# A selective scan whose odd states get their input product from TensorE

## The diff under test

- In odd states the product of `du` and B is made by TensorE. `du` is turned (tokens on partitions, 64 at a time) once for each pair and kept in SBUF; GpSimd makes 64 x 64 diagonals of B from a turned B, two tiles of 128 x 1024 for each pair; `spread_product` multiplies the two in 32 matmuls of 64 x 64 x 64 into PSUM. Even states keep the VectorE product and their scan is cut in two halves, one for each sequence, so that PSUM banks come free one by one: TensorE's product waits for the first half scan, the odd state's scan for TensorE's product.
- The convolution of pair 1 is made by TensorE as four shifted matmuls for each half, with weights folded by GpSimd; before, ScalarE made the first tap and VectorE the other three.
- The last state of each pair is weighed by VectorE out of PSUM, not by GpSimd from the copy.
- ScalarE makes the first two attention items' shifted inputs and copies x for pair 1; the tables of the attention are loaded and made earlier; the call orders of all engines are new, and the loop over the items begins at another point of its cycle.

```diff
-        dbu = ctx.enter_context(nc.psum_tensor("dbu", [128, HALVES, TOK], FP32))
-        high_banks = [ctx.enter_context(nc.psum_tensor(f"bank{i}", [128, 512], FP32)) for i in range(4, 8)]
-        psum = low_banks + [dbu[:, k, :] for k in range(HALVES)] + high_banks
+        dbu = ctx.enter_context(nc.psum_tensor("dbu", [128, 4, TOK], FP32))
+        high_banks = [ctx.enter_context(nc.psum_tensor(f"bank{i}", [128, 512], FP32)) for i in range(6, 8)]
+        psum = low_banks + [dbu[:, k, :] for k in range(4)] + high_banks
...
+        duT = [cv.rearrange("p k b s -> p k (b s)"),
+               w_conv.rearrange("p c k -> p (c k)").rearrange("p (k n) -> p k n", k=HALVES)]
+
+        dA = [esb(f"dA{i}", [128, 2, HALVES, SEQ]) for i in range(2)]
+        hst = [esb(f"hst{i}", [128, 2, HALVES, SEQ]) for i in range(RING)]
         cs = [esb(f"cs{i}", [128, TOK]) for i in range(2)]
...
+        def row_bank(n):
+
+            return psum[2 if n // 2 % 2 else 4]
+
+        def product_banks(n):
+
+            low = (n // 2 + n) % 2
+            return dbu[:, low:low + 2, :]
+
+        def weighed_before(g):
+
+            return g - g // STATE
...
+            def spread_b(f, q):
+
+                pool.wait_ge(bt_done, f + 1)
+                if f == 0:
+                    pool.wait_ge(diag_done, 1)
+                    if q:
+                        pool.wait_ge(s_mod, 3)
+                after(pool, made_done, f * (4 * q + 4))
+                pool.tensor_tensor(diag[q][:, :, :], diag_mask[:, :].unsqueeze(1).broadcast_to([128, 16, 64]),
+                                   bt[:, 4 * q:4 * q + 4, :].rearrange("p n t -> p (n t)").unsqueeze(2)
+                                   .broadcast_to([128, 16, 64]), ALU.mult).then_inc(diag_done, 1)
+
...
+            def fold_taps():
+
+                pool.wait_ge(s_wqkv, ALL_TABLES)
+                pool.wait_ge(s_win, 16)
+                pool.tensor_tensor(w_conv[:, :, :], w_conv[:, :, :],
+                                   w_in[:, 0:INNER].unsqueeze(2).broadcast_to([128, INNER, TAPS]),
+                                   ALU.mult).then_inc(taps_done, 1)
+
...
-                tile = hst[n % RING][:, :, :]
-                pool.tensor_tensor(tile, tile, cs[n % 2][:, :].unsqueeze(1).broadcast_to([128, HALVES, TOK]),
+                pool.wait_ge(cs_done, weighed_before(g) + 1)
+                tile = hst[n % RING][:, :, :, :]
+                pool.tensor_tensor(tile, tile, seqs(cs[weighed_before(g) % 2][:, :]).unsqueeze(2).broadcast_to([128, 2, HALVES, SEQ]),
...
+                    if f:
+                        act.wait_ge(u_done[1], f * 2 + k + 1)
+                        act.activation(us[f][:, k, :], head_banks(f, h)[k][:, :], ACT.Silu,
+                                       bias=conv_b[:, k:k + 1]).then_inc(us_done[1], 1)
+                        continue
+                    act.wait_ge(cv_done[h][k], TAPS - 1)
...
+            def keep_du(f, k):
+
+                act.wait_ge(duT_made, 2 * f + k + 1)
+                act.activation(duT[f][:, k, :], psum[k][:, :], ACT.Copy).then_inc(duT_done, 1)
...
+            def shift_first(e):
+
+                act.wait_ge(s_set_pool, 7)
+                act.wait_ge(xf_done, 1)
+                hi, x = hT[e % 2][0], rows_of(xf, e)
+                act.activation(hi[0:64, :], x[0:64, :], ACT.Copy)
+                act.activation(hi[64:128, 1:SEQ], x[64:128, 0:SEQ - 1], ACT.Copy).then_inc(ht_done, 1)
...
-                dve.wait_ge(bcB_done, g + 1)
+                dve.wait_ge(bcB_done, g // 2 + 1)
                 after(dve, scan_done, g)
-                dve.tensor_tensor(dbu[:, :, :], du[pair][:, :, :],
-                                  bB[:, :].unsqueeze(1).broadcast_to([128, HALVES, TOK]),
+                dve.tensor_tensor(product_banks(n).rearrange("p b (k s) -> p k b s", k=HALVES),
+                                  du[pair][:, :, :].rearrange("p k (b s) -> p k b s", b=2),
+                                  seqs(row_bank(n)[:, :]).unsqueeze(1).broadcast_to([128, HALVES, 2, SEQ]),
                                   ALU.mult).then_inc(dBu_done, 1)
 
-            def scan(pair, n):
+            def scan_half(pair, n, later):
 
                 g = pair * STATE + n
-                dve.wait_ge(dBu_done, g + 1)
+                b = later if n // 2 % 2 else 1 - later
+                dve.wait_ge(dBu_done, g // 2 + 1)
                 dve.wait_ge(dA_done, g + 1)
                 after(dve, y_done, g + 1 - RING)
-                dve.tensor_tensor_scan(hst[n % RING][:, :, :].rearrange("p k s -> p (k s)"),
-                                       dA[n % 2][:, :, :, :].rearrange("p k b s -> p (k b s)"),
-                                       dbu[:, :, :].rearrange("p k s -> p (k s)"),
-                                       0.0, ALU.mult, ALU.add).then_inc(scan_done, 1)
+                dve.tensor_tensor_scan(hst[n % RING][:, b, :, :].rearrange("p k s -> p (k s)"),
+                                       dA[n % 2][:, b, :, :].rearrange("p k s -> p (k s)"),
+                                       product_banks(n)[:, b, :], 0.0, ALU.mult, ALU.add
+                                       ).then_inc((half_done, scan_done)[later], 1)
+
+            def scan(pair, n):
+
+                g = pair * STATE + n
+                dve.wait_ge(made_done, g // 2 + 1)
+                dve.wait_ge(dA_done, g + 1)
+                after(dve, y_done, g + 1 - RING)
+                dve.tensor_tensor_scan(hst[n % RING][:, :, :, :].rearrange("p b k s -> p (b k s)"),
+                                       dA[n % 2][:, :, :, :].rearrange("p b k s -> p (b k s)"),
+                                       product_banks(n).rearrange("p b s -> p (b s)"), 0.0, ALU.mult, ALU.add).then_inc(scan_done, 1)
+
+            def weigh_last(pair):
+
+                dve.wait_ge(bcC_done, pair * STATE + STATE)
+                dve.wait_ge(scan_done, pair * STATE + STATE)
+                tile = hst[(STATE - 1) % RING][:, :, :, :]
+                dve.tensor_tensor(tile, tile, seqs(bC[:, :]).unsqueeze(2).broadcast_to([128, 2, HALVES, SEQ]),
+                                  ALU.mult).then_inc(last_weighed, 1)
...
+            def conv_u(k, back):
+
+                if back == 0:
+
+                    pe.wait_ge(taps_done, 1)
+                    pe.wait_ge(h_done[1], 2)
+                tap = TAPS - 1 - back
+                last = pe.matmul(seqs(head_banks(1, 1)[k][:, :])[:, :, back:], w_conv[:, k * 128:(k + 1) * 128, tap],
+                                 seqs(h_mod[:, :])[:, :, 0:SEQ - back], start=(back == 0), stop=(back == TAPS - 1),
+                                 skip_group_check=True)
+                if back == TAPS - 1:
+                    last.then_inc(u_done[1], 1)
+
...
-                after(pe, dBu_done, g)
-                pe.matmul(bB[:, :], sel[:, n, :], parts[pair][:, :], start=True,
+                    pe.wait_ge(sel_done, 3)
+                after(pe, scan_done, g - 1)
+                pe.matmul(row_bank(n)[:, :], sel[:, n // 2, :], parts[pair][:, :], start=True,
...
+            def turn_du(f, k):
+
+                pe.wait_ge(du_done[1], f + 1)
+                if f == 0:
+                    pe.wait_ge(du_done[0], 1)
+                for t in range(4):
+                    for b in range(2):
+                        at = b * SEQ + t * 64
+                        last = pe.matmul(psum[k][64 * b:64 * b + 64, t * 128:(t + 1) * 128],
+                                         du[f][:, k, at:at + 64], ident[:, :], start=True, stop=True)
+                last.then_inc(duT_made, 1)
+
+            def spread_product(pair, n):
+
+                g = pair * STATE + n
+                if n == 1:
+                    pe.wait_ge(duT_done, 2 * pair + 2)
+                if n % 8 == 1:
+                    pe.wait_ge(diag_done, 2 * pair + n // 8 + 2)
+                pe.wait_ge(half_done, g // 2 + 1)
+                made = product_banks(n)
+                for t in range(4):
+                    for k in range(HALVES):
+                        for m in range(2):
+                            for b in range(2):
+                                rows = slice(64 * b, 64 * b + 64)
+                                last = pe.matmul(made[64 * m:64 * m + 64, b, k * SEQ + t * 64:k * SEQ + (t + 1) * 64],
+                                                 duT[pair][rows, k, t * 128 + 64 * m:t * 128 + 64 * m + 64],
+                                                 diag[n // 8][rows, n % 8 // 2 * 4 + t, :], start=True, stop=True)
+                last.then_inc(made_done, 1)
...
-                pe.wait_ge(hc_done, pair * STATE + n + 1)
+                if n == STATE - 1:
+                    pe.wait_ge(last_weighed, pair + 1)
+                else:
+                    pe.wait_ge(hc_done, weighed_before(pair * STATE + n) + 1)
                 for k in range(HALVES):
-                    last = pe.matmul(yp[k][:, :], ident[:, :], hst[n % RING][:, k, :],
```

(156 more changed lines are left out.)

538 lines of the change are left out of this document (287 added, 251 removed).

## What the kernel has to compute

```python
u = conv(u, conv_w) + conv_b; u = silu(u)          # 4 taps, depthwise
delta_r, Bm, Cm = split(u @ W_x, [64, 80])
delta = softplus(delta_r @ W_dt + b_dt)
deltaA   = exp(delta[:, :, :, None] * A)           # (b, token, 256, 16)
deltaB_u = delta[..., None] * Bm[:, :, None, :] * u[..., None]
h = dA_t * h + dBu_t;  y_t = (h * c_t).sum(-1)     # along the tokens
y = (y + u * D) * silu(res);  out = y @ W_out
```

## The kernel as it stood

| | |
|---|---|
| median of 3 runs | 371.35 us (370.82 to 371.49) |
| the profiled execution, its own time | 371.21 us |
| its span in the profile (slowest core; others from 366.2) | 369.4 us |
| busy: PE, DVE, ACT, POOL | 316.0, 299.8, 258.1, 197.4 us |

### Profiler output for the unedited kernel

How to read it: one execution, slowest core, us unless ns; L and a number is a source line. 1 busy time by engine, 2 the same in 40 slices (tenths; PEclk the granted TensorE clock), 3 DMA queues, 4 the chain that set the end, 5 groups by cost and what they waited for, 6 DMA issues and landing times. The chain is left out here.

```text
span 369.4 us, 6067 instructions; the slowest of 8 cores (366.2 to 369.4 us)
## 1 busy us (share of the span) xinstructions
PE 316.0 (86%) x1945; PEld 213.9 (58%) x1945; DVE 299.8 (81%) x504; ACT 258.1 (70%) x513; POOL 197.4 (53%) x237
## 2 busy tenths in 40 slices
PE   7978693997849796497869999999999999997965
PEld 6755241434314332153548788887888888886844
DVE  1767999899898999978788979979798897975612
ACT  1756593899664447232858798997979889796733
POOL 2103975578869989647673744545475453640000
PEclk9996799899887989989989999999999999999986
DMA  7780000000000000000000000000000000000000
GB/s 135 205 229 1 1 0 1 0 0 2 0 0 0 0 2 2 0 0 0 0 2 0 4 2 2 0 3 1 2 2 3 0 3 3 15 2 17 0 14 17
DMA packets 10335, 6.16 MB, mean 17 GB/s; under 512 B 4817, under 2 KB 9407, under 8 KB 10303
## 3 DMA queue, kind: packets, MB, share of 16 engines
q1 hardware_dynamic: 9863, 5.57, 6.0%
q0 software_dynamic: 144, 0.07, 0.3%
q10 hardware_dynamic: 296, 0.13, 0.1%
HBM read 5.31 MB, written 0.52 MB: 16 GB/s over the span
## 5 line engine op out<-in xcount | busy, mean ns | idle before, releaser
L494 POOL TENSOR_TENSOR hst<-hst,cs 128x1024 f32<-128x1024 f32 x32 | 75.3, 2357 | 34.2 <-DVE hst L1184 30.1
L1184 DVE TENSOR_TENSOR_SCAN hst<-dA,dbu 128x1024 f32<-128x1024 f32 x32 | 73.2, 2286 | 3.9 <-ACT dA L669 2.9
L1726 PE MATMUL bank<-hst,ident 128*128 128x512 f32 x128 | 66.2, 647 | 3.2 <-DVE z L1204 3.0
L861 ACT ACTIVATE pr<-bank,nb,rn 128x128 f32<-128x128 f32 x128 | 48.4, 468 | 3.9 <-DVE nb L1297 2.7
L1733 PE MATMUL bank<-wqkv,hT 128*128 128x512 f32 x144 | 49.1, 452 | 1.2 <-DVE rot_b L1270 1.2
L669 ACT ACTIVATE dA<-delta,a_neg 128x510 f32<-128x510 f32 x64 | 42.3, 710 | 5.9 <-DVE hst L1184 4.3
L530 POOL TENSOR_TENSOR rot_a<-rot_a,rot_b 128x512 f32<-128x512 f32 x32 | 40.8, 1279 | 7.5 <-DVE rot_b L1270 6.6
L1726 PEld LDWEIGHTS bank<-hst,ident 128*128 128x128 f32 x128 | 26.3, 208 | 30.8 <-issue 24.0
L678 ACT ACTIVATE cs<-bank 128x512 f32<-128x512 f32 x32 | 18.9, 590 | 34.1 <-PE bank L1704 18.1
L1174 DVE TENSOR_TENSOR dbu<-du,bank 128x1024 f32<-128x1024 f32 x32 | 39.3, 1227 | 4.3 <-PE bank L1696 1.6
L1696 PE MATMUL bank<-parts,sel 96*128 96x512 bf16 x32 | 13.8, 430 | 27.5 <-DVE dbu L1174 27.5
(11 more groups left out here) (185 smaller groups left out, 688.4 us busy)
## 6 DMA issues: line engine op xcount, KB each, us to landing
wqkv_whole<-in_wqkv SPq DMA_DIRECT2D x2, 768.0 KB, 6.6
w_whole<-in_w SPq DMA_DIRECT2D x2, 341.0 KB
wo<-in_wo SPq DMA_DIRECT2D x1, 512.0 KB
out<-so SPq DMA_DIRECT2D x4, 128.0 KB, 1.8
xin<-in_x SPq DMA_DIRECT2D x2, 128.0 KB, 3.2
w_in<-in_W_in SPq DMA_DIRECT2D x1, 256.0 KB, 5.9
wmod<-in_wmod SPq DMA_DIRECT2D x1, 256.0 KB, 4.6
xin<-in_x SPq DMA_DIRECT2D x1, 256.0 KB, 9.1
```

Source lines behind the costliest of these rows:

```text
L494: pool.tensor_tensor(tile, tile, cs[n % 2][:, :].unsqueeze(1).broadcast_to([128, HALVES, TOK]), ALU.mult).then_inc(hc_done, 1)
L861: last = act.activation(pr[hp][:, k, :], sc[hp][:, k * 128:(k + 1) * 128], ACT.Exp, scale=rn[e % 2][t][:, h:h + 1], bias=nb[hp][:, k:k + 1])
L1184: dve.tensor_tensor_scan(hst[n % RING][:, :, :].rearrange("p k s -> p (k s)"), dA[n % 2][:, :, :, :].rearrange("p k b s -> p (k b s)"), db ...
L1726: last = pe.matmul(yp[k][:, :], ident[:, :], hst[n % RING][:, k, :], start=(n == 0), stop=(n == STATE - 1))
```

## Expected

VectorE was taken to set the scan's pace. The product exchange nearly cancels; the convolution's 4.4 us, shifts' about 3 us and about 2 us from last weighings and new order sum to about 9 us: 362 us, range 353 to 372.

## Measured

Faster: a run takes 6.0% less time than it did.

The changed kernel takes 349.1 us against 371.35 us: the ratio is 0.9404 (0.9388 to 0.942), so it is 22 us faster, more than the 9 us forecast and below the forecast range. The profiled execution has a span of 347.2 us on its slowest core.

What follows compares the result with a forecast made beforehand.

Steps and rivals of the forecast that it cites:

- the price of TensorE's product: Scan, odd states: 16 TensorE products of 32 small matmuls, 64 records each, about 2.0 us for one, 32 us in all.
- the exchange: Scan: moving every second product to TensorE nearly cancels, about 7.0 us per pair of states against 7.03.
- VectorE sets the pace in the scan: Selective scan: VectorE busy 19.37 of 20 us from 120 to 140 us; about 20 us less VectorE work after the change.
- The wait for TensorE: Scan: only the second half scan, about 1.15 us, hides the product; VectorE waits about 1.1 us per pair of states.
- queue delays: Scan: VectorE waits more where TensorE is still in a reduction of 1.88 us; about 0.2 us more per pair.
- The convolution, counted as 4.4 us: Second convolution: six VectorE steps of about 0.74 us go, 4.4 us, which stays as gain.
- Last weighings, shifts and the new order, counted as 5 us with the shifts: Shifts that ScalarE takes gain about 3 us; last weighings and the new order gain about 2 us.
- The way to the slower side: Scan: TensorE becomes the limit, its queue order delays scans 0.8 us per pair, 13 us, giving 375 us; chance of slower 0.19.

## Looking back

### Why the prediction was wrong

The prediction called the direction and the place right and the size wrong: it forecast 362 us (353 to 372), and the kernel takes 349.1 us against 371.35 us. The main cause of the gain is that the odd states' product is taken from VectorE and costs TensorE only 1.16 us each: with this product alone put back on VectorE, all else changed, the kernel took 366.2 us, 16.6 us more (up to 4.5 us of them may be an order of calls that was written for the other case).

**The step that failed: the price of TensorE's product.** The prediction took it as about 2.0 us, from an attention stage where 32 records of 64x64 matmuls with 128 columns took 1.10 us, scaled by the number of records (64). The records of the new product have 64 columns, and they took 1.16 us for 64: 18 ns each against 34 ns. The time went with the columns that are streamed (32 x 128 = 64 x 64 = 4,096), not with the count. With the small matmuls issued twice a product took 2.24 us and the kernel 368.8 us, and VectorE waited 28.9 us for the products in place of 9.8 us. At that price the exchange is worth nothing (366.2 us without it), which is what the prediction said of 2.0 us: its balance was right for the price that it put in. With 1.16 us in its own sum, 16 x 0.84 = 13.4 us less, it would have given 348.6 us; that this is so close is partly luck, since other terms were off in both directions.

A full 128x128 tile took 1.88 us for four records of 512 columns, 0.92 ns a column. At that rate the product's 64 records one after the other would be an estimated 3.8 us; it took 1.16 us, so the quarters of the array worked side by side. The Trainium skill, "TensorEngine Tiling (Array Packing)", section Key Properties, says that tiles operate independently and can load weights and multiply in parallel. The trace agrees with that.

Scaling by columns has a floor. In 128x64 tiles of the changed kernel 32 records of 65 columns took 1.15 us, and 16 records of 128 columns 1.09 us, but 32 records of only 8 columns still took 1.10 us (TensorE's timeline: start, duration in us, tile, shape of what is streamed):

```profile
66.14 1.10 PE L1879 MATMUL bank<-w_x,us 128*64 128x8 f32 x32
91.38 1.09 PE L1892 MATMUL bank<-ident,du 128*64 128x128 f32 x16
178.60 1.15 PE L2086 MATMUL bank<-vs,pT 128*64 128x65 f32 x32
```

The Trainium skill, "TensorEngine Tiling (Array Packing)", section Instruction Overhead, says that each matmul has an overhead of about 60 cycles and that a free dimension of 1 takes as long as one of 60. The trace agrees with such a floor, 34 ns a record for 8 columns against 36 ns for 65. At 64 columns the product has not sunk to it: halving the columns of a 64x64 tile from 128 to 64 still nearly halved the time, from 34 to 18 ns.

**VectorE sets the pace in the scan: right for the kernel before, no longer so for the changed one.** VectorE's busy time between the first product and the last scan's end fell from 122.9 to 98.7 us and the stretch from 130.9 to 112.9 us. About 20 us less work was forecast, with the shifts counted apart at 3 us; it was 24.2 us with the shifts. In the changed kernel TensorE is the fuller of the two, 110.3 us busy.

**The wait for TensorE: the mechanism right, the size wrong.** The product was to start behind the first half scan and be hidden by the second. The wait in each pair of states was forecast as 1.1 us with 0.2 us for queue delays; it was 0.61 us, 9.8 us in all against 21. Where TensorE was free in time it was 0.17 to 0.26 us with the product of 1.16 us and 1.24 us with one of 2.24 us, as that mechanism has it. The queue delays were underestimated: 8.5 of the 9.8 us stand in six pairs of states where the product began 0.6 to 2.7 us late, behind reductions and the matmuls of the second sequence pair's head. The sum also has two slips that partly cancel: a product of 2.0 us less 1.15 us of half scan leaves 0.85 us, not 1.1, and 6.9 + 0.2 is 7.1, not 7.0. And it was compared with 7.03 us of pure work for two states, as if VectorE had no idle time before; it had 8.0 us in the scan, and 14.2 us in the changed kernel.

**The convolution, counted as 4.4 us: too much.** With the second pair's convolution alone put back on ScalarE and VectorE, its 4.4 us of VectorE work cost 1.0 us (350.2 us). The waits for TensorE's product went from 9.8 to 5.9 us, in part because the steps fill one of them (2.72 us), in part because TensorE is rid of 6.2 us of work and comes to the products sooner. Taking work off VectorE here meant putting more on an engine that was just as full.

**Last weighings, shifts and the new order, counted as 5 us with the shifts.** Putting the weighing of each pair's last state and the first two shifts back cost 10.4 us (359.8 us), 9 of them behind the scan, where GpSimd stood 4.97 us at a shift that stands late in VectorE's queue, TensorE stood 3.73 us behind GpSimd, and the granted clock was 0.50 for the 4.7 us after that. How much is the parts' own is open. The order by itself gave nothing: with the four parts undone and the new order kept the kernel took 375.6 us, 4.2 us more than before. The costs of undoing single parts (16.6, 1.0 and 10.4 us) add up to 28.0 us, all together 26.4 us: they are not independent.

**The way to the slower side (TensorE becomes the limit, and its queue delays the scans): half met.** TensorE did become as much a limit as VectorE: it is busy for 110.3 of 112.9 us in the scan, from 60 to 80 us for all of 20.0 us while VectorE works 15.9, and its queue makes most of VectorE's waits. The kernel is faster all the same, because at 1.16 us for a product TensorE's work still fits into 112.9 us, less than the 130.9 us before. With the product doubled to 2.24 us TensorE is busy 128.4 us of 132.4 and the gain is gone. The changed kernel from 60 to 80 us (length, then busy us of TensorE, its loads, VectorE, ScalarE, GpSimd, granted clock):

```profile
60.00:80.00 20.00, 20.00 (x264) 10.48 (x257) 15.90 (x11) 17.38 (x29) 15.40 (x8) 1.00 0.01 2
```

**The clock.** The fuller TensorE kept its full clock (1.00 in the stretch, before 0.90), which is not what the gain consists of: with the product on VectorE and repeated row broadcasts in TensorE's gaps the clock rose from 0.89 to 0.96 and the time did not fall (368.9 against 366.2 us, ratios of 0.9916 and 0.9852). That the changed kernel needs the full clock is likely, since its TensorE has no room left, but no run tests it.

### What to carry to other kernels

Scale a price for small packed matmuls from a row of the same tile size by the columns streamed, down to about 64 columns, and look how the answer changes if it goes by columns or by count: here these were 1.1 and 2.2 us, and that alone decided between a gain of about 17 us and none. When work moves from the engine that sets the pace to one with room, place it so that it runs behind other work of the first engine (here half of a divided scan, at a cost of 0.05 us for each cut), compare with that engine's real period, gaps included, and add up the second engine's whole work: here it went from 99.5 of 130.9 us to 110.3 of 112.9 us, and most waits came from its queue. A second saving on the same engine is worth less once that second engine is full.

### What the runs showed of the hardware

- Packed fp32 matmuls of 64x64 with 64 columns came at 18 ns a record over the four quarters of the array (64 in 1.16 us), with their weight loads alongside: from 88.5 to 89.5 us, inside one product, matmuls were busy for 1.00 us and weight loads for 0.93 us.
- TensorE's granted clock was 1.00 through the changed kernel's scan, where it was busy for 110.3 of 112.9 us, and 0.90 in the kernel before, where it was busy for 99.5 of 130.9 us. With the weighing and the shifts put back it was busy for 1.27 of 5.33 us and then granted 0.50, the 1.2 GHz level, for 4.67 us, in which a reduction of 1.88 us took 3.62 us.
- VectorE's shift of 64x255 from SBUF to SBUF takes 0.29 us, but took 2.37 us where GpSimd was weighing a state at the same time: it began at 138.65 and ended at 141.02 us, just behind GpSimd's weighings of 136.12 to 140.86 us. The kernel before has it too (2.379 us from 153.08 us, beside a weighing of 152.97 to 155.31 us), while scans (2.286 us) and products of 128x1024 did not lengthen beside GpSimd. ScalarE, which makes these shifts in the changed kernel, took 0.41 us for each. The Trainium skill, "VectorE: DVE Perf Modes", section Two Vector instructions with no wait between them, speaks of a second SBUF read interface shared with GpSimd that one-input instructions use in a two-port mode. The trace agrees with such a shared path, though no run here isolated it.

```profile
138.00 0.63 DVE L1361 TENSOR_SCALAR hT<-xf 64x256 fp32r<-64x256 f32 x1
138.65 2.37 DVE L1362 TENSOR_SCALAR hT<-xf 64x255 fp32r<-64x255 f32 x1
...
154.05 0.29 DVE L1362 TENSOR_SCALAR hT<-xf 64x255 fp32r<-64x255 f32 x1
```

```profile
136.12 4.74 POOL L546 TENSOR_TENSOR hst<-hst,cs 128x1024 f32<-128x1024 f32 x2
```

These are VectorE and GpSimd in the run with the weighing and the shifts put back.
